# Doubling xk with an SBUF-to-SBUF transfer and a ScalarE copy in place of a matmul, in a DLRM tower with three CIN layers

## The edit

The constant matrix `twice` and every `feed_twice` matmul go. ScalarE still evacuates the half of z to SBUF, into `xk_once`. Then ScalarE issues a transfer from SBUF to SBUF that reads each of the 64 rows twice and writes 128 rows (`xk_twice`), waits for it, and copies these to the PSUM bank xk1 or xk2. For xk2 (`read_first`) transfer and copy stand on either side of `direct_1`; for xk1 the transfer is issued in `before_second` and the copy stands after the seventh group of the second layer. `xk_once` and the context operands of dense_1 become tensors of full height, whose unused rows GpSimd sets to zero once, and dense_1's context matmul is over 128 rows. The scratch for dynamic DMA is set to 4096 bytes a partition.

```diff
+COPIED_AFTER = 6
...
-        two_halves = sb("two_halves", [P, COLS + P])
-        xk_once, twice = two_halves[HALF:P, 0:COLS], two_halves[HALF:P, COLS:]
-        wt1_ctx, context_now = two_halves[0:CONTEXT, 0:HID1], two_halves[0:CONTEXT, COLS:]
+        xk_once = sb("xk_once", [P, COLS])
+        xk_twice = sb("xk_twice", [P, COLS])
+        wt1_ctx = sb("wt1_ctx", [P, HID1])
+        context_now = sb("context_now", [P, P])
...
+            nc.gpsimd.memset(xk_once[0:HALF, :], 0.0)
+            nc.gpsimd.memset(wt1_ctx[:, :], 0.0)
+            nc.gpsimd.memset(context_now[:, :], 0.0).then_inc(zeroed, 1)
...
-                nc.scalar.activation(xk_once, z_of(q)[0:HALF, :], ACT.Relu,
+                nc.scalar.activation(xk_once[HALF:P, :], z_of(q)[0:HALF, :], ACT.Relu,
                                      bias=bias[layer][0:HALF, :]).then_inc(xk_once_ready[layer + 1], 1)
+
+            def copy_out(layer, tile):
+
+                act.wait_ge(xk_once_ready[layer], tile + 1)
+                act.wait_ge(xk_ready[1], tile + 1 if layer == 2 else tile)
+                if layer == 1 and not (isinstance(tile, int) and tile == 0):
+                    act.wait_ge(xk_ready[2], tile)
+                act.dma_start(xk_twice[:, :], xk_once[HALF:P, :].unsqueeze(1).broadcast_to([HALF, 2, COLS]))\
+                    .then_inc(xk_twice_loaded[layer], 16)
+
+            def copy_in(layer, tile):
+
+                act.wait_ge(xk_twice_loaded[layer], 16 * (tile + 1))
+                nc.scalar.copy(xk[layer][:, :], xk_twice[:, :]).then_inc(xk_ready[layer], 1)
...
                     def read_first():
                         feed(1, q, number(i, first_layer[-1]) + 1)
+                        copy_out(2, tile)
                         direct_1(i, q)
+                        copy_in(2, tile)
...
                             feed(0, q + 1, number(i, next_zeroth[-1]) + 1)
+                            copy_out(1, tile + 1)
                             direct_0(*((i, q + 1) if q < TILES - 1 else (i + 1, 0)), z_of(q + 1))
...
+                            if next_zeroth and group is second_layer[COPIED_AFTER]:
+                                copy_in(1, tile + 1)
...
-            def feed_twice(layer, tile):
-
-                pe.wait_ge(xk_once_ready[layer], tile + 1)
-                nc.tensor.matmul(xk[layer][:, :], twice, xk_once, start=True, stop=True).then_inc(xk_ready[layer], 1)
...
-                    if group.g == feed_after:
-                        feed_twice(feed_layer, feed_tile)
...
-                         (wt1_ctx, context_now)]
+                         (wt1_ctx[:, :], context_now[:, :])]
...
-                        contract(i, next_zeroth, tile + 1, q + 1, 0, 2, tile)
-                    else:
-                        feed_twice(2, tile)
+                        contract(i, next_zeroth, tile + 1, q + 1)
...
-                        contract(i, second_layer, tile, q, 2, 1, tile + 1)
-                    else:
-                        contract(i, second_layer, tile, q)
+                    contract(i, second_layer, tile, q)
...
-    nc = bacc.Bacc("TRN2", target_bir_lowering=False, num_devices=1)
+    nc = bacc.Bacc("TRN2", target_bir_lowering=False, num_devices=1, dynamic_dma_scratch_size=4096)
```

More of the change, by code:

```diff
@@ L302, in build @@
         gathered = [sem("gathered_early"), sem("gathered_late"), sem("gathered_last")]
+        zeroed = sem("zeroed")
         turned = sem("turned")
@@ L319, in build @@
         w_twin_loaded = sem("w_twin_loaded")
-        twice_loaded = sem("twice_loaded")
+        xk_twice_loaded = [None, sem("xk1_twice_loaded"), sem("xk2_twice_loaded")]
         summed_10 = sem("summed_10")
@@ L334, in _ @@
             sp.dma_start(ident[:], t["ident"]).then_inc(ident_loaded, 16)
-            sp.dma_start(twice, t["twice"]).then_inc(twice_loaded, 16)
             def store_x0t(i, pairs_used=None):
@@ L395, in loads @@
                             sp.wait_ge(h1_ready, i)
-                        sp.dma_start(context_now, t["context_t"][i, :, :]).then_inc(context_loaded, 16)
+                        else:
+                            sp.wait_ge(zeroed, 1)
+                        sp.dma_start(context_now[0:CONTEXT, :], t["context_t"][i, :, :]).then_inc(context_loaded, 16)
                     if last and q == TILES - 1:
@@ L502, in _ @@
                 act.dma_start(bias[l][:], t[f"b{l}"].rearrange("(p a) -> p a", a=1)).then_inc(bias_loaded, 16)
+            act.wait_ge(zeroed, 1)
             act.dma_start(wt1_10[HALF:P, :], t["W_top1"][0:HALF, :]).then_inc(mlp_w_loaded, 16)
@@ L506, in _ @@
             act.dma_start(wt1_2[:], t["W_top1"][P:2 * P, :]).then_inc(mlp_w_loaded, 16)
-            act.dma_start(wt1_ctx, t["W_top1"][2 * P:, :]).then_inc(mlp_w_loaded, 16)
+            act.dma_start(wt1_ctx[0:CONTEXT, :], t["W_top1"][2 * P:, :]).then_inc(mlp_w_loaded, 16)
             act.dma_start(wt2[:], t["W_top2"].rearrange("(c p) n -> p c n", p=P)).then_inc(mlp_w_loaded, 16)
@@ L618, in _ @@
             feed(0, 1, START_GROUPS)
+            copy_out(1, 0)
             direct_0(0, 0, z_of(1))
+            copy_in(1, 0)
             def work(i, first=False, last=False):
@@ L813, in turn, with contract @@
                 last.then_inc(turned, 1)
-            def feed_twice(layer, tile):
-                pe.wait_ge(xk_once_ready[layer], tile + 1)
-                nc.tensor.matmul(xk[layer][:, :], twice, xk_once, start=True, stop=True).then_inc(xk_ready[layer], 1)
-            def contract(i, layer, tile, q, feed_after=None, feed_layer=None, feed_tile=None):
+            def contract(i, layer, tile, q):
                 which = layer[0].layer
@@ L890, in _ @@
             pe.wait_ge(w_twin_loaded, 16 * 2)
-            pe.wait_ge(twice_loaded, 16)
+            pe.wait_ge(zeroed, 1)
             contract(None, START[0], 0, 1)
-            feed_twice(1, 0)
             def work(i, first=False, last=False):
@@ L911, in work @@
                         turn(i + 1, 0)
-                    if next_zeroth:
-                        contract(i, second_layer, tile, q, 2, 1, tile + 1)
-                    else:
-                        contract(i, second_layer, tile, q)
+                    contract(i, second_layer, tile, q)
                     if q == 0 and not first:
@@ L944 @@
     give("ident", np.eye(P, dtype=np.float32))
-    give("twice", np.repeat(np.eye(HALF, dtype=np.float32), 2, axis=1))
     give("context_t", np.asarray(inputs["dense_ctx"]).reshape(BLOCKS, P, CONTEXT).transpose(0, 2, 1))
```

## What the kernel has to compute

```python
x0 = xk = e                       # [2048, 39, 16], gathered from 39 tables
for idx, (W, b) in enumerate(params):          # 3 layers, 128 outputs each
    z = relu(einsum('bhd,bkd,hks->bsd', x0, xk, W) + b[None, :, None])
    if idx != 2:
        xk = z[:, :64, :]         # half goes on to the next layer
        direct.append(z[:, 64:, :])
    else:
        direct.append(z)
logit = sum(concatenate(direct, axis=1), axis=-1)      # [2048, 256]
h = concatenate([logit, dense_ctx], axis=1)            # [2048, 272]
h = relu(h @ W_top1 + b_top1)
h = relu(h @ W_top2 + b_top2)
y = h @ W_top3
```

## Where the time went without the edit

| | |
|---|---|
| time, median of 3 | 2678.47 us (2676.16 to 2678.89) |
| the profiled execution | 2680.71 us, its span 2678.6 us |
| TensorE (PE) busy | 2550.2 us, 95% |
| VectorE (DVE) busy | 2248.3 us, 84% |
| GpSimd (POOL) busy | 2131.1 us, 80% |
| ScalarE (ACT) busy | 1289.1 us, 48% |
| DMA queue q1, hardware | 461.31 MB, 57.0% of 16 engines |
| DMA queue q10, hardware | 4.60 MB, 0.7% |

### Its profile

The page is one execution under the profiler, slowest core; times in us unless marked ns, Lnnn a source line. Parts: engine busy times, 40 slices in busy tenths (PEclk is TensorE's granted clock), DMA queues, the critical chain, the costliest instruction groups (busy, mean ns, idle before and its releaser), DMA issues. The chain is left out here.

```text
span 2678.6 us, 32475 instructions
## 1 busy us (share of the span) xinstructions
PE 2550.2 (95%) x8896; PEld 1594.6 (60%) x8896; DVE 2248.3 (84%) x2042; ACT 1289.1 (48%) x1504; POOL 2131.1 (80%) x1300
## 2 busy tenths in 40 slices
PE   0699999999999999999999999999999999999998
PEld 0365666656566565666656566666666656566665
DVE  1589889888888989889898888979889798888985
ACT  1255445545545545445445445545445455445543
POOL 6698787887888888788888888888788888876654
PEclk9999999999999999999999999999999999999998
DMA  4757656566556657656566656657656666656641
GB/s 86 196 163 214 186 152 206 144 192 209 157 182 206 165 163 215 176 160 206 148 192 206 170 172 203 183 150 209 194 149 199 166 186 194 194 158 192 208 133 56
DMA packets 122511, 471.41 MB, mean 176 GB/s; under 512 B 26091, under 2 KB 57966, under 8 KB 82227
## 3 DMA queue, kind: packets, MB, share of 16 engines
q1 hardware_dynamic: 93456, 461.31, 57.0%
q0 software_dynamic: 19968, 5.15, 2.1%
q10 hardware_dynamic: 9059, 4.60, 0.7%
HBM read 463.30 MB, written 7.61 MB: 176 GB/s over the span
## 5 line engine op out<-in xcount | busy, mean ns | idle before, releaser
L432 POOL TENSOR_TENSOR product_lo<-products,product_hi 128x1024 fp32r<-128x1024 f32 (+1 forms) x640 | 1524.1, 2396 | 376.6 <-ACT product_hi L559 371.6
L713 DVE TENSOR_TENSOR products<-xk,x_bcast 128x1024 f32<-128x1024 f32 x1024 | 1210.3, 1214 | 326.5 <-PE xk L818 239.9
L559 ACT CAST product_hi<-products 128x1024 fp32r<-128x1024 f32 (+1 forms) x640 | 669.9, 1049 | 969.4 <-DVE products L713 909.7
L838 PE MATMUL z_bank<-products,w_whole 128*128 128x512 f32 (+2 forms) x2176 | 1015.9, 594 | 2.8 <-DVE products L713 2.8
L846 PE MATMUL z_bank<-product_hi,w_hi 128*128 128x512 f32 (+1 forms) x1920 | 952.5, 496 | 22.8 <-ACT product_hi L559 22.6
L424 POOL DMA_INDIRECT gathered_x<-in_tbl,ids_now x624 | 602.2, 965 | 141.2 <-issue 124.9
L848 PE MATMUL z_bank<-product_hi,w_lo 128*128 128x512 f32 (+1 forms) x1792 | 705.6, 394 | 0.0
L852 PE MATMUL z_bank<-product_lo,w_hi 128*128 128x512 f32 (+1 forms) x1920 | 606.3, 397 | 30.3 <-POOL product_lo L432 30.0
L838 PEld LDWEIGHTS z_bank<-products,w_whole 128*128 128x128 f32 (+2 forms) x2176 | 408.3, 189 | 335.0 <-issue 284.7
L846 PEld LDWEIGHTS z_bank<-product_hi,w_hi 128*128 128x128 f32 (+1 forms) x1920 | 362.0, 189 | 289.5 <-issue 180.5
L852 PEld LDWEIGHTS z_bank<-product_lo,w_hi 128*128 128x128 f32 (+1 forms) x1920 | 354.1, 188 | 143.5 <-POOL product_lo L432 61.9
(11 more groups left out here) (31 smaller groups left out, 569.0 us busy)
## 6 DMA issues: line engine op xcount, KB each, us to landing
x_bcast<-x0t_scratch SPq DMA_DIRECT2D x256, 1024.0 KB, 11.4
x_pair<-x0t_scratch SPq DMA_DIRECT2D x128, 546.0 KB
x_bcast<-x0t_scratch SPq DMA_DIRECT2D x64, 768.0 KB, 9.5
x_pair<-x0t_scratch SPq DMA_DIRECT2D x64, 468.0 KB
x_bcast<-x0t_scratch SPq DMA_DIRECT2D x64, 256.0 KB, 9.7
x_stack<-x0t_scratch SPq DMA_DIRECT2D x192, 78.0 KB
gathered_x<-in_tbl,ids_now POOLq DMA_INDIRECT x624, 5.1
x0t_scratch<-x0t SPq DMA_DIRECT2D x16, 256.0 KB
```

Source lines behind the costliest of these rows:

```text
L432: nc.gpsimd.tensor_tensor(product_lo[0:r, at, 0:group.n, :], product_of(i, group, group.c, group.n), product_hi[0:r, at, 0:group.n, :].bit ...
L559: nc.scalar.copy(product_hi[0:r, at, 0:group.n, :], product_of(i, group, group.c, group.n))\
L713: last = nc.vector.tensor_tensor(product_of(i, group, c, n), a.unsqueeze(1).broadcast_to([r, n, COLS]), b, ALU.mult)
L838: last = nc.tensor.matmul(z_now, w_whole[0:r, place[which, c], :], product_of(i, group, c, 1)[:, 0, :], start=(c == 0), stop=(ends and c = ...
```

## Measured

Change in run time: +15.6%.

The changed kernel takes 3096.72 us (median; 3085.67 to 3102.49) against 2677.31 us before: ratio 1.1563, 95% interval 1.1529 to 1.1598. It is 419 us slower. Every measured time of a kernel here is the median of its executions, which lie within 0.6% of each other, but for one of 5260 us of the kernel with the copies on VectorE, slow for a reason that isn't known and left out of its ratio.

The account below looks back on a forecast made before the run. TensorE, busy 95% of the span, was taken to bound the kernel. Saving 2.2 us per tile against 2.5 us of new waiting gave +0.3 us per tile, +20 us over 64 tiles: 2698 us, range 2620 to 2790 us.

Parts of the forecast that it names:

- +0.3 us a tile: Net per tile: 2.5 us of added TensorE waiting against 2.2 us of matmuls saved, +20 us over 64 tiles.
- The time of xk2's transfer: Between ScalarE's ReLU and VectorE's products: 256 KB transfer 4 to 4.5 us plus copy, about 5 us, 2.9 us later than before.
- The quiet row: The only SBUF-to-SBUF transfer on record, 32 KB with little else moving, landed in 1.8 us; basis for the transfer estimate.
- For xk1 this is hidden: At xk1, the longer transfer and copy cost nothing, since VectorE is still making second-layer products.
- The average wait: TensorE waits about 3.4 us for GpSimd's low part after xk2; tower work covers some, averaging 2.5 us over four tiles.
- What the matmuls were worth: On TensorE, taking out all 128 feed matmuls saves at most 143 us, 2.2 us per tile, down to about 2535 us.
- 0.6 us of slack: Behind xk2, GpSimd's first low part ends at about 1210.8 and TensorE takes it at 1211.43, 0.6 us later.
- Its best case: Transfer lands in about 3 us despite pair loads; waits average 1.4 us, 0.8 us per tile kept; faster given chance 0.34.

## Looking back

### Why the prediction was wrong

The forecast was 2698 us, slower by 20 us; the kernel takes 3097 us, slower by 419 us. The direction was right, the size off by a factor of twenty. The direction was in part luck: it came from +0.3 us a tile, the small difference between two terms that were both far off.

**The main cause.** The transfers share the 16 DMA engines with SyncE's loads of x0 rows (x_pair and x_stack, here the pair loads, and x_bcast), nearly all of the 461 MB of SyncE's queue, and wait behind them: a 256 KB transfer from SBUF to SBUF that takes 3.0 us alone takes 7.1 us as a median in the changed kernel and up to 13.3 us. In one of the slow cases it had no packet under way for 6.8 us after its issue, while the loads kept the engines 98% busy. With those loads cut to a few rows the changed kernel takes 2625.7 us and the kernel before, cut in the same way, 2636.8 us: without the traffic the loss of 419 us is a gain of 11 us. The Trainium skill, in "DMA: Bandwidth & Descriptors", section "Issuing engines are not separate DMA queues", says that transfers issued by the scalar, sync and gpsimd engines run on the same 16 DMA engines and interleave, whichever engine started them. This case agrees: on ScalarE's own queue the transfer took 7.1 us as a median beside SyncE's loads and 3.0 us with these thinned.

**The time of xk2's transfer (the step that failed most).** The prediction put the transfer at 4 to 4.5 us, from a 32 KB transfer of 1.8 us and the pair loads beside it, and VectorE's start at 5 us after the ReLU. For xk2 the transfer took 7.3, 9.4, 3.0 and 9.5 us in the four tiles of a block, and VectorE started 8.0, 10.2, 3.8 and 10.2 us after the ReLU. The 3.0 us is the tile in which SyncE's loads come late, because they wait for a store. The quiet row was stretched by about 2.5 us where the neighbours of one tile bring 1.8 MB at about the same moment (x_pair 546, 546 and 468 KB, x_stack three times 78 KB). With xk2 put back on the matmul and xk1 left on the transfer the kernel takes 2805 us, 291 us less. In the changed kernel the stretches from the ReLU of layer 1 to that of layer 0, behind xk2's transfer, grew by 22.6 us a block, 362 us in all.

**"For xk1 this is hidden".** False in this traffic. The prediction had looked at VectorE alone, which still had second-layer products to make. But xk1's transfer is issued while SyncE issues the x_bcast loads, and takes 4.5 to 12.7 us. Its copy stands in ScalarE's queue ahead of casts that TensorE needs, and a late xk1 reaches VectorE as well. In the second tile even xk2's blocked copy held up work for TensorE that the prediction had not counted, the tower's output row ahead of the transposes (75.5 us of waiting). With xk2 on the matmul, ScalarE still stood idle 301.5 us for xk1's 64 transfers, and the kernel was 128 us slower than before although 64 matmuls were gone. Alone on the DMA engines the transfer takes 3 us, and there xk1 is indeed hidden.

**The average wait.** The prediction took 2.5 us a tile, since the tiles with tower work would cover all or part of the delay. TensorE's time without work rose by 429 us over 64 tiles, 6.7 us a tile.

**What the matmuls were worth.** The prediction credited 2.2 us a tile, 143 us, in full. The matmuls did leave TensorE's busy time, 143.7 us of it; but the kernel could not use most of that time. With the transfer replaced by two short ScalarE copies the kernel takes 2638 us, 39 us less than before: 126 us of busy time went and 84 us of waiting came, as TensorE caught up with VectorE's and GpSimd's products: the stretches behind xk2 stayed at 9.1 us each, though a matmul of 1.1 us had left each of them. The prediction had seen only 0.6 us of slack in this chain, and yet gave "down to about 2535 us" for the matmuls alone, with no wait in it. Its best case, a transfer of 3 us and 2625 us for the kernel, would keep 53 us. With SyncE's loads thinned the transfer does take 3 us and the kernel 2625.7 us, but that number is no confirmation: the thinning alone gives the kernel before 43 us, and against this the change gains 11 us.

**The clock.** The prediction had no term for it. In waits of several microseconds the granted clock falls from 2.4 to 1.2 GHz: the stretch from 1497.0 to 1503.8 us of the trace, which begins while TensorE stands idle for 5.7 us, is at 0.50 of full speed, where it was 1.00 before the wait. The remaining matmuls take 130 us more in all. The Trainium skill describes this in "TensorE: Matmul & The Clock Gate", section "HAM oscillation — how this bites in real kernels": the work behind a wait for a DMA starts cold. The trace agrees, with 0.50 behind that wait. Yet in the one place where filler matmuls lifted the clock, in the fourth tile from 0.76 to 0.91, the stretch took 16.8 us in place of 16.7, so there the clock is a symptom. In the second tile they ran behind the wait and themselves cost 2.2 us a block. With four of them (their result is overwritten) ahead of the second layer in three tiles of four, the other matmuls took 76 us less in all, and the kernel 3112 us in place of 3097.

**Where the wait stands, and in which order the loads go.** Two ways out that are easily believed were not enough. With waits and copies on VectorE the kernel takes 3088 us: less is blocked behind late transfers, but some transfers come later still. With the pair loads held back until xk2's transfer has landed, xk2 lands in 3.0 us, xk1 in 11.5 us, and the kernel takes 3118 us; with the x_bcast loads held back as well it takes 2944 us: x_bcast then comes late to VectorE (239.4 us of waits, 41.9 in the kernel before), and xk1's transfer still takes 7.3 to 10.6 us.

Still open: whether smaller or later loads of x0 rows could make room for the transfers in full; whether a transfer behind the x_bcast loads waits in the DMA engines or before them, on its way from the issue to its first packet; and what the lower clock costs in the second tile and behind xk1's late transfer in the third, where no filler filled the wait.

### What to carry to other kernels

A transfer that other work waits for is priced by what else is in the DMA engines at that moment, not by its bytes or by a quiet row; look in the timeline at what the other queues issue just before and after it. A DMA share of 57% says little on this: here the loads came in bursts at 82 to 99% of the engines' time, and holding one back handed the delay to the next. Before work is moved off a busy engine, find what the chain behind it gives once the engine comes sooner: here 143 us of busy time was worth 39 us even with xk ready for VectorE 2.7 us after the ReLU, nearly as soon as before (2.1 to 2.6 us).

### What the runs showed of the hardware that was not expected

- A transfer that is issued behind a row of large loads starts late, not only slowly. With the x_bcast loads in issue, its first packet came 6.8 to 7.0 us after the issue (fourth tile of the changed kernel, and three of four tiles with the pair loads held back); alone it came after 1.2 us. With only pair loads beside it the first packet came at 1.3 us, and the last ended at 8.7 us in place of 2.6 us.
- Filling a wait with matmuls raised the clock of the work behind it (from 0.76 to 0.91 in the fourth tile's stretch; over the kernel a full-precision matmul took 610 ns in place of 634 ns as a mean) and still gained nothing.
